# A pre-norm attention and mixture-of-experts layer: the attention part's instruction order rewritten on every engine

## The diff under test

Every engine's order in the first part is written anew. The lead-in now covers batches 0 to 2 as a hand-laid list, the loop runs from batch 3, and the tail is a hand-laid list too. Batch 1's transposed rows go to the second buffer xn2t_odd, so that its transposing DMA no longer waits for batch 0's scores. Products that ran whole (t, v, scores, pv, down) can be issued in parts. Loads of x for batches 1 to 3 are issued ahead of the first two weight chunks; weight chunks are loaded in pairs in the lead-in. ScalarE scales and splits weight chunks 0 and 1 ahead of the high half of wm, the operand of the first t product. The semaphores of the prepared operands and of the norm shifts are split, and the table of pairs and the table of singles move between other VectorE work of the tail. GpSimd's list, most of VectorE's and ScalarE's, and the loop bodies other than TensorE's are left out of this diff.

```diff
...
             return xnt if b == B - 1 else (xn2t, xn2t_odd)[b % 2]
 
+        def xnt_of(b):
+
+            return xn2t_odd if b == 1 else xnt
+
         def h_of_tile(t):
 
-            return h_odd if t < SHARED and t % 2 else h
+            return h_odd if isinstance(t, int) and t < SHARED and t % 2 else h
+
+        def prefix_bank(r):
+
+            return (Y, NB * E) if r == 0 else (PT1, 0) if r == B - 1 else (G[1], 0)
 
...
             def xn_transpose(b):
 
                 if b >= B:
                     return
-                wait(sp, s_mm, NB * b)
+                if b != 1:
+                    wait(sp, s_mm, NB * (1 if b == 2 else b))
                 sp.wait_ge(xn_lo, b + 1)
-                sp.dma_start_transpose(xnt[:, :].rearrange("p (n r) -> p n r", r=P),
+                sp.dma_start_transpose(xnt_of(b)[:, :].rearrange("p (n r) -> p n r", r=P),
                                        xnrow[:, :]).then_inc(xnt_in, 16)
...
+                         wv.rearrange("(k p) d -> p k d", p=P)).then_inc(wv_in, 16)
+            sp.dma_start(tt[:, 1024:1024 + 2 * KD * E].bitcast(F32).rearrange("p (k d) -> p k d", k=KD),
+                         router.rearrange("(k p) d -> p k d", p=P)).then_inc(small_in, 16)
+            sp.dma_start(biases[:, 0:E], bias.partition_broadcast(P)).then_inc(small_in, 16)
+            x_load(1)
+            x_load(2)
+            x_load(3)
+            w_load(0)
+            w_load(1)
             xn_transpose(0)
             sp.wait_ge(c_dve, 2)
             sp.dma_start(out[T:T + P, :], p32[:, 0:D]).then_inc(dump_in, 16)
-            x_load(2)
+            w_load(2)
+            w_load(3)
+            xn_transpose(1)
+            w_load(4)
+            x_load(4)
+            p_transpose(0, 0)
+            p_transpose(0, 1)
+            p_transpose(0, 2)
+            w_load(5)
+            p_transpose(0, 3)
+            xn_transpose(2)
+            w_load(6)
+            p_transpose(1, 0)
+            p_transpose(1, 1)
+            w_load(7)
+            p_transpose(1, 2)
...
-            for i in range(B):
+
+            for i in range(FILL, B):
                 iteration(i)
-            xn2_transpose(B - 1, 0)
-            xn2_transpose(B - 1, 1)
-            w_load(4 * B + 2)
-            w_load(4 * B + 3)
-            out_base(B - 3)
-            out_base(B - 2)
+            w_load(33)
+            w_load(34)
+            xn2_transpose(7, 0)
+            xn2_transpose(7, 1)
+            out_base(5)
+            w_load(35)
...
-            act.wait_ge(qk_in, 48)
-            act.wait_ge(small_in, 32)
-            copy(wvs[:, 0:KD * D], tt[:, 0:1024].bitcast(F32), WS).then_inc(prep_hi, 1)
-            copy(rw[:, 0:KD * E], tt[:, 1024:1024 + 2 * KD * E].bitcast(F32), WS).then_inc(prep_hi, 1)
-
-            act.wait_ge(prep_mm, 1)
-            copy(wm[:, 0:KD * D], PT0[:, :], WS).then_inc(prep_hi, 1)
-            for g in range(2):
-                w_scale(g)
-                w_high(g)
+            w_scale(0)
+            w_high(0)
+            w_scale(1)
+            w_high(1)
+            wm_high()
             xn_normalise(1)
+            xn_high(1)
+            w_scale(2)
             t_high(0, 0)
-            xn_high(1)
+            w_high(2)
...
-                iteration(i)
-            ta, tb = 2 * B - 4, 2 * B - 3
-            row_numbers(B - 2)
-            add_shared(2 * B - 5)
-            ffn_half(ta, 0)
-            last_xn2_low(0)
-            ffn_gate(ta, 1)
-            last_xn2_low(1)
-            ffn_up(ta, 1)
-            ffn_low(ta, 0)
-            ffn_low(ta, 1)
-            ffn_half(tb, 0)
-            ffn_low(tb, 0)
-            ffn_half(tb, 1)
-            add_shared(ta)
-            read_logits(B - 1, PT0)
-            ffn_low(tb, 1)
-            chain = route(B - 1)
-            one_hots(B - 1, chain)
-            weights(B - 1, chain)
-            places(B - 1, PT1)
-            row_numbers(B - 1)
-            add_shared(tb)
-            for half in range(2):
-                ffn_half(SHARED - 2, half)
-                ffn_low(SHARED - 2, half)
...
+            router_low()
+            bias_rows()
+            aggregate_1(2)
+            stats_1(3)
+            shift_1(2)
+            t_low(0, 0)
+            t_low(0, 1)
+            row_max(0, 0)
+            minus_max(0, 0)
+            row_max(0, 1)
+            minus_max(0, 1)
+            v_low(0, 0)
+            row_max(0, 2)
+            p_low(0, 0)
+            minus_max(0, 2)
+            row_max(0, 3)
+            p_low(0, 1)
+            minus_max(0, 3)
+            p_low(0, 2)
+            v_low(0, 1)
+            aggregate_1(3)
+            row_sums(0)
+            p_low(0, 3)
...
+            for i in range(FILL, B):
+                iteration(i)
+            row_numbers(6)
+            add_shared(11)
+            last_xn2_low(0)
+            ffn_gate(12, 0)
+            ffn_up(12, 0)
+            ffn_gate(12, 1)
+            last_xn2_low(1)
+            ffn_up(12, 1)
+            ffn_low(12, 0)
+            ffn_low(12, 1)
+            ffn_gate(13, 0)
+            ffn_up(13, 0)
+            ffn_gate(13, 1)
+            ffn_low(13, 0)
+            read_logits(7)
+            ffn_up(13, 1)
+            route(7)
+            ffn_low(13, 1)
+            weights(7)
+            ffn_gate(14, 0)
+            places(7)
+            ffn_gate(14, 1)
+            ffn_up(14, 0)
+            row_numbers(7)
+            ffn_up(14, 1)
+            add_shared(12)
+            ffn_low(14, 0)
+            table_of_pairs()
+            ffn_low(14, 1)
+            ffn_gate(15, 0)
+            add_shared(13)
+            ffn_up(15, 0)
             table_of_singles()
-            ffn_half(SHARED - 1, 0)
-            add_shared(SHARED - 2)
-            ffn_low(SHARED - 1, 0)
-            ffn_half(SHARED - 1, 1)
-            ffn_low(SHARED - 1, 1)
+            ffn_gate(15, 1)
+            add_shared(14)
...
+            def counts():
+
+                pe.wait_ge(x1_put, NB * B)
+                pe.wait_ge(px_dve, 3 * B - 1)
+                mm(PT2[:, 0:E], ones[:, :], cumh[:, :], start=True, stop=True).then_inc(cnt_mm, 1)
+
+            wm_product()
+            t_product(0, 0, 2)
+            v_product(0, 0, 2)
+            scores(0, 0, 4)
+            v_product(1, 0, 1)
+            t_product(1, 0, 2)
+            pv(0, 0, 1)
+            v_product(1, 1, 2)
+            pv(0, 1, 3)
+            scores(1, 0, 2)
+            pv(0, 3, 4)
+            scores(1, 2, 4)
+            t_product(2, 0, 2)
+            pv(1, 0, 2)
+            v_product(2, 0, 1)
+            pv(1, 2, 4)
+            v_product(2, 1, 2)
+            scores(2, 0, 3)
+            logits(0)
+            shared_gate_up(0, 0)
+            scores(2, 3, 4)
...
             def iteration(i):
 
-                ta, tb = 2 * i - 4, 2 * i - 3
-                scores(i)
-                shared_gate_up(ta, 0)
-                shared_gate_up(ta, 1)
-                shared_gate_up(tb, 0)
+                scores(i, 0, 3)
+                shared_gate_up(2 * i - 4, 0)
+                scores(i, 3, 4)
+                shared_gate_up(2 * i - 4, 1)
+                shared_gate_up(2 * i - 3, 0)
+                shared_gate_up(2 * i - 3, 1)
                 logits(i - 1)
-                shared_down(ta)
-                shared_gate_up(tb, 1)
-                t_product(i + 1)
-                pv(i)
-                v_product(i + 1)
-                if i == 1:
-                    pe.wait_ge(p_lo, NB * i + 1)
-                elif i > 1:
-                    pe.wait_ge(f_sg, 4 * (i - 2) + 4)
-                prefix(i - 1, G[1])
-                shared_down(tb)
-
-            t_product(0)
-            v_product(0)
-            for i in range(B):
+                pv(i, 0, 2)
+                shared_down(2 * i - 4, 0, 1)
+                pv(i, 2, 3)
+                shared_down(2 * i - 4, 1, 2)
+                t_product(i + 1, 0, 1)
+                pv(i, 3, 4)
+                shared_down(2 * i - 3, 0, 2)
+                t_product(i + 1, 1, 2)
+                v_product(i + 1, 0, 1)
+                prefix(i - 1)
+                v_product(i + 1, 1, 2)
+
+            for i in range(FILL, B):
                 iteration(i)
-            ta, tb = 2 * B - 4, 2 * B - 3
-            shared_gate_up(ta, 0)
-            shared_gate_up(ta, 1)
-            shared_gate_up(tb, 0)
-            shared_down(ta)
-            shared_gate_up(tb, 1)
-            logits(B - 1, PT0)
-            shared_down(tb)
-            shared_gate_up(SHARED - 2, 0)
-            prefix(B - 1, PT1)
-            shared_gate_up(SHARED - 2, 1)
-            pe.wait_ge(x1_put, NB * B)
-            pe.wait_ge(px_dve, 3 * B - 1)
-            mm(PT2[:, 0:E], ones[:, :], cumh[:, :], start=True, stop=True).then_inc(cnt_mm, 1)
-            shared_gate_up(SHARED - 1, 0)
-            shared_down(SHARED - 2)
-            shared_gate_up(SHARED - 1, 1)
+            shared_gate_up(12, 0)
```

(360 more changed lines are left out.)

466 lines of the change are left out of this document (232 added, 234 removed).

## What the kernel has to compute

```python
x = x + attention(layernorm(x), Wq, Wk, Wv)      # causal, one head of width 256, per batch
x = x + ffn(layernorm(x))
# ffn: a shared expert on every token, plus 8 routed experts of inner width 512
#   shared = (silu(x @ gate.T) * (x @ up.T)) @ down.T
#   probs  = sigmoid(x @ router_w.T + routing_bias);  scores, idx = top_k(probs, 2);  scores /= sum(scores)
#   routed = sum over the two chosen experts of score * ((silu(x @ gate_e) * (x @ up_e)) @ down_e)
```

## The kernel as it stood

| | before |
|---|---|
| median of 3 runs | 621.8 us (616.63 to 623.59) |
| the profiled execution's own time | 614.65 us |
| its span in the trace | 612.9 us |
| PE busy | 527.0 us, 86% |
| VectorE busy | 380.4 us, 62% |
| ScalarE busy | 308.1 us, 50% |
| GpSimd busy | 292.0 us, 48% |
| mean granted TensorE clock | 0.953 of full speed |

### Its profile

The page is one execution under the profiler, slowest core; times in us unless marked ns, Lnnn a source line. Parts: engine busy times, 40 slices in busy tenths (PEclk is TensorE's granted clock), DMA queues, the critical chain, the costliest instruction groups (busy, mean ns, idle before and its releaser), DMA issues.

```text
span 612.9 us, 14689 instructions
## 1 busy us (share of the span) xinstructions
PE 527.0 (86%) x4521; PEld 426.6 (70%) x4522; DVE 380.4 (62%) x933; ACT 308.1 (50%) x578; POOL 292.0 (48%) x236
## 2 busy tenths in 40 slices
PE   2663789989898999695779999999999999999990
PEld 1442477768786878583648888788888888888870
DVE  4636489898989797944855545554454545554540
ACT  5656577677777766443124344434444444434430
POOL 2536276767676765761601443444353443434443
PEclk9968699999999999996969999999999999999995
DMA  6573738696958585551333655566455565455442
GB/s 196 163 186 79 187 78 234 123 229 121 234 122 200 130 192 140 147 140 54 106 88 55 87 85 81 78 92 86 69 79 86 79 94 79 71 87 86 69 56 30
DMA packets 147545, 70.45 MB, mean 115 GB/s; under 512 B 122384, under 2 KB 140560, under 8 KB 147504
## 3 DMA queue, kind: packets, MB, share of 16 engines
q1 hardware_dynamic: 133904, 50.69, 38.8%
q0 software_dynamic: 13600, 19.22, 17.9%
HBM read 19.48 MB, written 23.54 MB: 70 GB/s over the span
## 4 chain that ended last, share of the span: by engine, by line
PE 58%; DVE 13%; DMA 9%; SPq 6%; POOL 5%; issue 5%; ACT 2%; POOLq 0%; ACTq 0%; DVEq 0%
PE bank L1406 25%; PE bank L1423 14%; PE bank L1623 6%; DMA xnt<-xnrow 6%; SPq L339 4%; PE bank L1496 4%; PE bank L1638 3%; PE bank L1473 3%; PE bank L1533 2%; SPq L348 2%; DVE th L1106 2%; DVE th L1115 2%; POOL rstd L507 1%; PE bank L1512 1%; POOL rows L561 1%
## 5 line engine op out<-in xcount | busy, mean ns | idle before, releaser
L1406 PE MATMUL bank<-xn2t,w 128*128 128x256 f16 x1728 | 196.8, 273 | 0.0
L1406 PEld LDWEIGHTS bank<-xn2t,w 128*128 (+1 forms) x1728 | 168.9, 98 | 23.1
L610 POOL DMA_INDIRECT out<-p,wm x56 | 88.1, 1573 | 114.4 <-issue 49.5
L1106 DVE SCALAR_TENSOR_TENSOR th<-th,bank 128x512 f32<-128x512 f32 x88 | 60.1, 683 | 86.1 <-ACT th L699 85.8
L1423 PE MATMUL bank<-w,h 128*128 (+1 forms) x864 | 100.7, 273 | 3.1 <-DVE z L1033 1.9
L1423 PEld LDWEIGHTS bank<-w,h 128*128 128x128 f16 x864 | 83.3, 98 | 15.3 <-issue 3.0
L655 ACT ACTIVATE h<-th 128x512 f16<-128x512 f32 x72 | 45.4, 630 | 92.2 <-DVE th L1115 90.5
L537 POOL TENSOR_TENSOR w<-wst,w 128x768 f16<-128x768 f32 x36 | 59.2, 1647 | 52.7 <-ACT w L655 52.4
L699 ACT ACTIVATE th<-bank 128x512 f32<-128x512 f32 x88 | 52.3, 594 | 50.8 <-PE bank L1406 50.8
L946 DVE TENSOR_TENSOR h<-th,h 128x512 f16<-128x512 f32 x72 | 49.8, 692 | 40.6 <-ACT h L655 40.5
L561 POOL DMA_INDIRECT rows<-xrow,sidx x56 | 57.2, 1021 | 14.5 <-issue 13.5
(11 more groups left out here) (150 smaller groups left out, 741.2 us busy)
## 6 DMA issues: line engine op xcount, KB each, us to landing
wst<-w_all SPq DMA_DIRECT2D x36, 384.0 KB, 3.9
x<-x SPq DMA_DIRECT2D x8, 512.0 KB, 6.4
out<-x SPq DMA_DIRECT2D x8, 512.0 KB, 3.3
rows<-xrow POOLq DMA_DIRECT2D x1, 1192.5 KB, 7.0
rows<-xrow,sidx POOLq DMA_INDIRECT x56
out<-p,wm POOLq DMA_INDIRECT x56, 4.1
wm<-rows SPq DMA_DIRECT2D x28, 9.0 KB, 2.1
xn2t<-rows SPq DMA_TRANSPOSE x28, 3.6
```

What stands on the lines that cost most here:

```text
L610: cc.indirect_dma_start(out, bass.IndirectOffsetOnAxis(ap=index, axis=0), part, None, compute_op=ALU.add).then_inc(y_out, 16)
L1106: d.scalar_tensor_tensor(out=tb, in0=tb, scalar=1.0, in1=G[half][:, :], op0=ALU.add, op1=ALU.mult).then_inc(f_sg, 1)
L1406: ins = mm(dst, w_ap(j, ws, m * MAT + k * I + (2 * half + i) * P, P), moving(ms * KD + k), start=(cnt == 0), stop=(cnt == 3 * KD - 1))
```

## A guess before measuring

The change was to act on the first 310 us, with the routed part behind bound by PE and unchanged. Lead-in 12, tail 11 and middle rounds 2 us sum to 25 us off 621.8, so 597 us, range 582 to 613.

## Timing with the edit

Faster: a run takes 6.5% less time than it did.

| | before | after |
|---|---|---|
| median | 621.04 us (615.0 to 626.63, 10 runs) | 578.54 us (576.24 to 582.67, 10 runs) |
| the profiled execution's own time | 614.65 us | 579.3 us |
| span in the trace | 612.9 us | 577.5 us |
| mean granted TensorE clock | 0.953 | 0.98 |

The ratio of the times is 0.9354, with a 95% interval of 0.9311 to 0.9396: 42.5 us less by the medians, against a forecast of 25. The traces differ by 35.4 us. The profiled execution of before is shorter than all its other runs here, which reach 626.63 us, so the traces can place 35 of the 42 us.

A forecast was written before the change was run, and what follows sets the result against it.

The forecast's parts named there:

- The lead-in's room: Lead-in: PE waits of 9.72 and 6.41 us plus 4 us of slow clock; 18 of 20 us taken as returned.
- The charge for a later start: Lead-in: about 3.6 MB of loads ahead of wm's high half, some 18 us at 195 GB/s; 6 us charged.
- the first wait: Lead-in: PE's 9.72 us wait for batch 1's transposed rows, which batch 1's own buffer was to remove.
- three batches in flight: Lead-in: was to fill most of PE's 6.41 us wait for batch 2's transposed rows.
- The feared other side: ScalarE's wait costs 12 us, VectorE loses 5 us in each of five rounds: about 628 us; slower by over 1%, chance 0.06.

## Looking back

### Why the prediction was wrong in size

The main cause: the program's first part was a chain of engines that each worked through a fixed list, and its lists for the first three batches and for the last ones parked TensorE, that is, left it waiting at one item while others stood behind it. New lists took 22.6 us out of the lead-in, counted to the start of batch 3's scores, and 15.7 us out of the tail; the middle rounds gave 3.3 us back. Putting only the lead-in's order back cost 21.8 us (600.33 us against 578.54), and putting only the tail's order back cost 14.9 us (593.42 us). The two together make 36.7 us, about what the two traces differ by (35.4 us). How much of the lead-in's share each engine's list made, the runs do not show, beyond the two items below.

- **That the change helps, and that lead-in and tail are the places, was right.** The forecast was 25 us, to 597 us, with a range of 582 to 613; the measured medians differ by 42.5 us (621.04 to 578.54, ratio 0.9354, 0.9311 to 0.9396). Of the 25 us, 18 were to come from the lead-in, less 6 for a later first product, 11 from the tail and 2 from the middle rounds.
- **The lead-in's room was counted too small; this is the step that failed most.** The prediction took 20 us as there to be won: two waits of TensorE for transposed rows (9.72 and 6.41 us) and 4 us of slow clock behind them. The whole stretch from batch 0's t product to batch 3's scores was 92.26 us with 27.04 us idle; the changed kernel needs 67.82 us with 6.12 idle. Left out was, above all, a wait of 6.42 us for batch 0's second transposed rows, at the router's product, behind which batch 2's work stood in TensorE's list; it is 1.61 us in the changed kernel. So 24.4 us came back, 20.9 of them idle time and 3.5 slow clock, where 18 had been taken.
- **The charge for a later start was too large.** 6 us were set against the gain, for about 3.6 MB of loads at the 195 GB/s that the first 15 us of before had moved. The loads that the prediction names, three times 512 KB and twice 384 KB, make only about 2.4 MB; 3.6 comes out only with batch 0's x and the attention's weight matrices, which stood ahead before as well. And 195 GB/s was no limit: the changed kernel moved 246 GB/s in the same 15 us. ScalarE waited 1.34 us for the first weight chunk, and the first t product started 1.83 us later (18.63 for 16.80 us). Together with the point above this makes 22.6 us of a forecast 12.
- **Batch 1's own buffer does not remove the first wait by itself; the prediction said that it does.** With the old order and the buffer kept, TensorE waited 9.70 us for batch 1's rows, against 9.72 before: the transposing stood in the queue behind two transposes of attention weights, and the buffer had nothing to free. With the new order and the buffer taken back, the kernel lost 11.8 us (590.3 us): batch 1's transposing went out 5.11 us later, and batch 2's, which then had to wait for batch 1's scores, 12.05 us later. Batch 1's scores ended 6.4 us later and batch 3's scores started 13.1 us later, so about half of what the buffer gives under the new order lies behind batch 2's rows, which the prediction put down to three batches in flight. And with the buffer in place but batch 2's transposing issued behind batch 1's attention weights it lost 12.3 us (590.8 us). So the buffer saves none of the first wait under the old order, and taking away either it or that one place in the queue costs some 12 us, over half of what the whole new lead-in is worth.
- **Three batches in flight leave no slack.** In the run with the one DMA issue moved, batch 2's t product started 12.70 us later than in the changed kernel and batch 3's scores 13.14 us later. TensorE's list holds other work, but behind the parked product.
- **The tail was forecast at 11 us and gave 15.7** (83.65 to 67.92 us from batch 7's scores to the first routed product). The mechanism was the one named, weight loads ahead of the last transposes and tables in gaps; only its size was too low. (The tail's lists went back as a whole in the run that shows it, so the two parts are told apart by the traces alone.) Idle time fell by 12.6 us (21.45 to 8.87) and the same matmuls took 3.15 us less at the better clock. Before, ScalarE stood 6.79 us at a weight chunk loaded behind four transposes, ahead of a tanh that was ready. What is left is a wait of 5.42 us at the last shared down product, behind the table of singles.
- **The middle rounds gave nothing, where 2 us had been forecast.** From batch 3's to batch 7's scores they take 122.85 us before and 126.13 after; in the four experiments, which run the same new loop, 123.4 to 126.1 us. So the new loop is not faster, and by 0.5 to 3.3 us not as fast in these traces. The feared other side, VectorE losing 5 us in each of five rounds, did not come: 25 us are not among these 3.3.
- **A gap costs TensorE more than its own length.** In the kernel before, behind gaps of 9.72 and 6.41 us, the same twelve matmuls took 4.36 and 5.30 us, and 2.76 us behind one of 0.68. With the buffer taken back, 5.73 us of the 13.29 us that the lead-in grew are matmuls running longer, at a granted clock of 0.89 of full speed in that stretch instead of 1.00. So the prediction was right to charge the slow clock beside the gaps. The Trainium skill ("TensorE: Matmul & The Clock Gate", section "What's actually happening") tells of two clock levels, 1.2 and 2.4 GHz, where the default is the lower and activity releases the higher; the trace agrees, as 5.30 us is nearly twice 2.76.

Put together, 6.4 us more from the lead-in, 4.2 us less charge and 4.7 us more from the tail, less 5.3 us in the middle rounds, lead from the forecast 25 us to 35.0, and the traces differ by 35.4. Taken off the 621.8 us that the prediction started from, 35.4 us would give 586.4 us, inside its range; the measured 578.54 us lie 3.5 us below it.

What stays open is the rest of the 42.5 us. The profiled execution of before (614.65 us) is the shortest of the runs of that kernel, which go up to 626.63 us and, beside the experiments, to 627.97; the changed kernel's runs spread less (576.24 to 582.67 us). In the runs beside the experiments the kernel before had a median of 616.77 us, which would leave 38.2 us. Why the runs of before spread more, no run here shows.

### What to carry to other kernels

Price a lead-in or a tail by the whole idle time of the bounding engine between two landmarks that both versions share, not by the two largest waits, and add the slow clock behind each gap. Where every engine runs a fixed list, look for the item that stands ahead of ready work: a transposing behind others in the DMA queue, a weight load behind transposes, a block of small table work ahead of the last tile. A freed buffer pays only once the lists let the transfer go out earlier, and new lists pay in full only where the buffer is free; try them together, and look at which later transfer the buffer lets go. A transfer rate read from a stretch that asked for little is no bound on what more loads will get.

### What was not expected of the hardware

Small VectorE operations took over 2 us where GpSimd worked beside them. In the changed kernel, one of the tables' operations on one partition of 120 elements, from VectorE's timeline, and the GpSimd operation beside it:

```profile
269.74 2.40 DVE L1405 TENSOR_TENSOR phl<-phl 1x120 f32<-1x120 f32 x1
```

```profile
270.33 1.65 POOL L581 TENSOR_TENSOR w<-wst,w 128x768 f16<-128x768 f32 x1
```

It ends at 272.14 us, just after GpSimd's (271.98). With the tail's order put back, where GpSimd's operation fell elsewhere, this operation took 0.27 us, and one of 8 elements took 2.35 us instead (0.15 us for its like ahead of it), ending at 284.12 us with GpSimd's at 284.08:

```profile
281.77 2.35 DVE L1434 SCALAR_TENSOR_TENSOR phl<-phl 1x8 f32<-1x8 f32 x1
```

```profile
282.43 1.65 POOL L581 TENSOR_TENSOR w<-wst,w 128x768 f16<-128x768 f32 x1
```

The Trainium skill ("GPSIMD Engine Reference", section "Specifications") says that GpSimd's interfaces to the on-chip memory are shared with VectorE, with contention for VectorE instructions that read two inputs from there; the traces agree as far as the ends go, which fall together in both. The starts do not: by the profile each VectorE operation begins 0.59 or 0.66 us ahead of GpSimd's, at a time when it should have been over before GpSimd's began. It cost some 2 us ahead of the last tile in each of these two tails. That it is contention, and whether the kernel would end sooner without it, no run shows.
